# Finishing a mixture-of-experts block on one core: the residual added in DRAM for ten tiles and by VectorE for six

**Profile.** How to read it: one execution, slowest core, us unless ns; L and a number is a source line. 1 busy time by engine, 2 the same in 40 slices (tenths; PEclk the granted TensorE clock), 3 DMA queues, 4 the chain that set the end, 5 groups by cost and what they waited for, 6 DMA issues and landing times.

```text
span 527.9 us, 10790 instructions
## 1 busy us (share of the span) xinstructions
PE 450.2 (85%) x2672; PEld 288.2 (55%) x2673; DVE 353.6 (67%) x808; ACT 308.1 (58%) x697; POOL 275.0 (52%) x263
## 2 busy tenths in 40 slices
PE   4898689999999985799999999999999999998000
PEld 3777257676777753546555555555555555554000
DVE  0778689989999459625666666666666666666283
ACT  1699778877788655035555555555555555555040
POOL 4455689888899848303344333333333333432163
PEclk9999999999999998579999999999999999999555
DMA  6943243333233444041222222222222222232432
GB/s 248 371 142 120 80 149 108 104 121 103 92 115 110 124 137 160 20 130 32 40 42 40 40 40 40 40 40 40 40 39 41 39 41 39 39 47 24 133 115 83
DMA packets 35261, 46.26 MB, mean 88 GB/s; under 512 B 3297, under 2 KB 30754, under 8 KB 35106
## 3 DMA queue, kind: packets, MB, share of 16 engines
q1 hardware_dynamic: 26064, 33.82, 19.6%
q0 software_dynamic: 7536, 10.36, 12.2%
q10 hardware_dynamic: 1634, 1.75, 1.1%
HBM read 32.29 MB, written 11.53 MB: 83 GB/s over the span
## 4 chain that ended last, share of the span: by engine, by line
PE 54%; DVE 20%; DMA 7%; POOL 6%; issue 6%; ACT 5%; DVEq 0%; POOLq 0%; SPq 0%; ACTq 0%
PE PS L1350 18%; PE PS L1362 13%; PE PS L1340 7%; PE PS L1366 6%; DVE mx L865 3%; DVE rsum L889 2%; DVE AT L878 2%; DMA stage<-L_ffn_W 2%; PE PS L1198 2%; POOL WE L298 2%; PE PS L1135 2%; DMA acc_rows<-AT,sslot 2%; PE PS L1319 2%; DVE AT L982 2%; POOL AT L492 1%
## 5 line engine op out<-in xcount | busy, mean ns | idle before, releaser
L743 ACT ACTIVATE AT<-PS,b1T 128x128 f32<-128x128 f32 x312 | 88.5, 366 | 93.5 <-PE PS L1340 93.5
L1025 DVE SCALAR_TENSOR_TENSOR AT<-AT 128x512 f16<-128x512 f32 x78 | 54.1, 693 | 82.7 <-ACT AT L748 82.7
L1350 PE MATMUL PS<-WE,R 128*128 x468 | 109.2, 384 | 0.0
L567 POOL DMA_INDIRECT acc_rows<-AT,sslot x39 | 62.9, 1613 | 88.5 <-DVE AT L1053 88.5
L1362 PE MATMUL PS<-WE,AT 128*128 x312 | 103.7, 379 | 3.2 <-ACT AT L748 1.8
L1366 PE MATMUL PS<-WE,AT 128*128 x312 | 85.1, 273 | 0.4 <-DVE AT L1025 0.2
L546 POOL DMA_INDIRECT AT<-xn_rows,gslot x39 | 38.7, 993 | 89.0 <-DVE gslot L999 77.6
L298 POOL TENSOR_TENSOR WE<-stage,WE 128x1024 f16<-128x1024 f32 (+1 forms) x32 | 69.6, 2180 | 19.7 <-ACT stage L291 19.3
L1350 PEld LDWEIGHTS PS<-WE,R 128*128 128x128 f16 x468 | 46.2, 99 | 48.2 <-issue 2.7
L1036 DVE COPY AT<-PS 128x512 f32<-128x512 f32 x78 | 50.0, 682 | 6.2 <-PE PS L1350 5.8
L748 ACT ACTIVATE AT<-AT 128x512 f16<-128x512 f32 x78 | 49.1, 629 | 2.5
(11 more groups left out here) (172 smaller groups left out, 778.1 us busy)
## 6 DMA issues: line engine op xcount, KB each, us to landing
stage<-L_ffn_W SPq DMA_DIRECT2D x30, 512.0 KB, 3.6
X<-x SPq DMA_DIRECT2D x4, 512.0 KB, 12.8
xn_rows<-BUF SPq DMA_DIRECT2D x16, 128.0 KB, 1.7
XR<-BUF SPq DMA_DIRECT2D x16, 128.0 KB, 2.0
acc_rows<-XR SPq DMA_DIRECT2D x4, 512.0 KB, 3.6
AT<-acc_rows SPq DMA_DIRECT2D x4, 512.0 KB, 5.9
out<-X SPq DMA_DIRECT2D x4, 512.0 KB, 2.9
WE<-L_xattn_Wk SPq DMA_DIRECT2D x2, 512.0 KB, 6.9
```

Of the source, the lines that this page charges most:

```text
L567: pool.indirect_dma_start(acc_dram, bass.IndirectOffsetOnAxis(ap=scol[s], axis=0), ys[:, s, :], None, compute_op=ALU.add).then_inc(sc[s], 16)
L743: m = act.activation(g32[:, j, :], PS[:, 2 + h, P * (j % 4):P * (j % 4 + 1)], ACT.Gelu, bias=b1T[:, bass.ds(e * HC + j, 1)], scale=1 / W_S ...
L1025: dve.scalar_tensor_tensor(g16[:, 1, part, :].rearrange("p j n -> p (j n)"), g32[:, part, :].rearrange("p j n -> p (j n)"), H_SCALE, g16[: ...
L1350: m = pe.matmul(PS[:, h, :], xsT16[:, a, c, :], wp, start=(n == 0 and a == HIGH), stop=(n == 3))
```

**Starting point.**

- median of three runs: 530.38 us (529.75 to 531.59)
- the profiled execution, its own time: 529.65 us
- its span in the trace: 527.9 us
- attention and routing, to the first expert block: to about 228 us
- the expert loop, to the last scatter's landing: to 494.95 us
- the tail: 494.97 us to the end
- busy over the span: PE, DVE, ACT, POOL: 85%, 67%, 58%, 52%

**Computes.**

```python
x = x + tanh(g_xattn) * cross_attention(layernorm(x), ctx)      # 16 heads, 64 context rows
# second step, on flat = layernorm(x), 2048 x 256
probs = softmax(flat @ gate_W)                                  # 8 experts, top 2
out = 0.5 * gelu(flat @ shared_W + shared_b)
for e in range(8):
    h = gelu(flat @ W1[e] + b1[e])
    out = out + combine[:, e:e + 1] * (h @ W2[e] + b2[e])
out = (out - mean(out)) * rsqrt(var(out) + 1e-5) * gamma + beta
x = x + tanh(g_ffn) * out
```

**Change tried.** The tail works in five pieces, of 2, 4, 4, 4 and 2 tiles, instead of four pieces of four. For the first three pieces (ten tiles) the residual is added in DRAM: a DMA on SP's queue stores these ten tiles of `X` to `out` already in the routing stage, and in the tail GpSimd issues for each piece a DMA that adds the rows of `F` to those rows of `out` (`add_out_rows`, `accum_op=ALU.add`). For the fourth piece VectorE adds `X` (`residual`), the fifth is done by VectorE with `centre` and `finish`, and both are stored from `F`. GpSimd's additions of the tail are gone; its five powers remain. VectorE's order in the tail now takes the statistics of piece k, the scales of piece k - 1 and the gain of piece k - 2 in each turn. The broadcast of the second bias moves ahead of the fourth store of `acc_rows`.

```diff
@@ -31,7 +31,8 @@
 HC = HID // P
 JC = INNER // P
 
-LAST_BY_DVE = [0, 0, 0, 2]
+TAIL = [slice(0, 2), slice(2, 6), slice(6, 10), slice(10, 14), slice(14, 16)]
+ADDED_IN_DRAM = 3
 MTILES = (CHOICES * TOKENS + EXPERTS * (P - 1)) // P
 PAIRS = CHOICES * TILES
 BANK = 512
...
@@ -403,7 +404,11 @@
                     wait(sp, x2T_ready, i + 1)
                     sp.dma_start(at(XN2T, i), xn2T_b[v % 2][:, :, :].rearrange("p c n -> p (c n)")
                                  ).then_inc(st_x2T[v % 2], 16)
+            early = slice(0, TAIL[ADDED_IN_DRAM].start)
             for k in range(B):
+                if k == 1:
+                    sp.wait_ge(x_beta, early.stop)
+                    sp.dma_start(out_t[:, early, :], X[:, early, :]).then_inc(st_x, 16)
                 if k < 2:
                     q = QUARTERS * EXPERTS - 2 + k
                     low_written(sp, q - 2)
@@ -412,21 +417,21 @@
                 tiles = slice(TPB * k, TPB * (k + 1))
                 sp.wait_ge(z_gelu, TPB * (k + 1))
                 sp.dma_start(acc_rows[:, tiles, :], XN2T[:, tiles, :]).then_inc(st_acc[k], 16)
-            for k in range(2):
-                sp.wait_ge(st_acc[k], 16)
-            sp.dma_start(b2_bc, b2.rearrange("e n -> (e n)").partition_broadcast(P)
-                         .rearrange("p (e n) -> p e n", e=EXPERTS)).then_inc(ld_b2, 16)
+                if k == 2:
+                    for half in range(2):
+                        sp.wait_ge(st_acc[half], 16)
+                    sp.dma_start(b2_bc, b2.rearrange("e n -> (e n)").partition_broadcast(P)
+                                 .rearrange("p (e n) -> p e n", e=EXPERTS)).then_inc(ld_b2, 16)
             for s in range(2):
                 sp.wait_ge(sc[s], 16 * ((MTILES - s + 1) // 2))
-            for k in range(B):
-                sp.dma_start(F[:, TPB * k:TPB * (k + 1), :], acc_rows[:, TPB * k:TPB * (k + 1), :]
-                             ).then_inc(ld_f[k], 16)
-            for k in range(B):
+            for k, tiles in enumerate(TAIL):
+                sp.dma_start(F[:, tiles, :], acc_rows[:, tiles, :]).then_inc(ld_f[k], 16)
+            late = TAIL[ADDED_IN_DRAM:]
+            for k, tiles in enumerate(late):
                 sp.wait_ge(f_out, k + 1)
-                wait(sp, f_last, sum(LAST_BY_DVE[:k + 1]))
-                sp.dma_start(out_t[:, TPB * k:TPB * (k + 1), :], X[:, TPB * k:TPB * (k + 1), :]
-                             ).then_inc(st_out, 16)
-            sp.wait_ge(st_out, 16 * B)
+                sp.dma_start(out_t[:, tiles, :], F[:, tiles, :]).then_inc(st_out, 16)
+            sp.wait_ge(st_out, 16 * len(late))
+            sp.wait_ge(add_out, 16 * ADDED_IN_DRAM)
             sp.wait_ge(pad_acc, 16)
 
         @block.gpsimd
@@ -570,18 +575,17 @@
             mixture_steps(pool, mix)
 
 
-            def add_residual(k):
-                part = slice(TPB * k, TPB * (k + 1) - LAST_BY_DVE[k])
+            pool.wait_ge(st_x, 16)
+
+            def add_out_rows(k):
                 pool.wait_ge(f_gam, k + 1)
-                pool.tensor_tensor(X[:, part, :], X[:, part, :], F[:, part, :], ALU.add).then_inc(f_out, 1)
-
-            for k in range(B):
-                tiles = slice(TPB * k, TPB * (k + 1))
+                pool.dma_start(out_t[:, TAIL[k], :], F[:, TAIL[k], :], accum_op=ALU.add).then_inc(add_out, 16)
+
+            for k, tiles in enumerate(TAIL):
                 pool.wait_ge(f_ve, k + 1)
-                pool.tensor_tensor(rstd[:, tiles], nmr[:, tiles], mhalf[:, 0:TPB], ALU.pow).then_inc(f_pow, 1)
-                if k >= 1:
-                    add_residual(k - 1)
-            add_residual(B - 1)
+                pool.tensor_tensor(rstd[:, tiles], nmr[:, tiles], mhalf[:, tiles], ALU.pow).then_inc(f_pow, 1)
+                if 2 <= k < ADDED_IN_DRAM + 2:
+                    add_out_rows(k - 2)
 
         @block.scalar
         def _(act):
@@ -759,9 +763,9 @@
 
             mixture_steps(act, mix)
 
-            for k in range(B):
+            for k, tiles in enumerate(TAIL[:-1]):
                 act.wait_ge(f_rstd, k + 1)
-                for t in range(TPB * k, TPB * (k + 1) - LAST_BY_DVE[k]):
+                for t in range(tiles.start, tiles.stop):
                     m = act.activation(F[:, t, :], F[:, t, :], ACT.Identity, bias=nmr[:, t:t + 1],
                                        scale=rstd[:, t:t + 1])
                 m.then_inc(f_norm, 1)
@@ -1059,52 +1063,63 @@
             mixture_steps(dve, mix)
 
 
-            def own(k):
-                return range(TPB * (k + 1) - LAST_BY_DVE[k], TPB * (k + 1))
-
             def statistics(k):
-                tiles = slice(TPB * k, TPB * (k + 1))
+                tiles = TAIL[k]
                 dve.wait_ge(ld_f[k], 16)
-                for t in range(TPB * k, TPB * (k + 1)):
+                for t in range(tiles.start, tiles.stop):
                     m = dve.bn_stats(st[:, t, :], F[:, t, :])
                 link(m)
-                for t in range(TPB * k, TPB * (k + 1)):
+                for t in range(tiles.start, tiles.stop):
                     m = dve.bn_aggr(mv[:, t, :], st[:, t, :])
                 link(m)
                 dve.tensor_scalar(nmr[:, tiles], mv[:, tiles, 1], LN_EPS * ACC_SCALE ** 2, None, ALU.add
                                   ).then_inc(f_ve, 1)
-                for t in own(k):
-                    dve.scalar_tensor_tensor(F[:, t, :], F[:, t, :], mv[:, t, 0:1], tgam[:, :], ALU.subtract,
-                                             ALU.mult).then_inc(f_cen, 1)
 
             def scales(k):
 
-                tiles = slice(TPB * k, TPB * (k + 1))
+                tiles = TAIL[k]
                 dve.wait_ge(f_pow, k + 1)
                 dve.scalar_tensor_tensor(nmr[:, tiles], mv[:, tiles, 0], -1.0, rstd[:, tiles], ALU.mult, ALU.mult
                                          ).then_inc(f_rstd, 1)
 
+            def gain(k):
+                tiles = TAIL[k]
+                part = F[:, tiles, :]
+                dve.wait_ge(f_norm, k + 1)
+                dve.tensor_tensor(part, part, tgam[:, :].unsqueeze(1).to_broadcast([P, tiles.stop - tiles.start, D]),
+                                  ALU.mult).then_inc(f_gam, 1)
+
+            def centre(k):
+                for t in range(TAIL[k].start, TAIL[k].stop):
+                    dve.scalar_tensor_tensor(F[:, t, :], F[:, t, :], mv[:, t, 0:1], tgam[:, :], ALU.subtract,
+                                             ALU.mult).then_inc(f_cen, 1)
+
             def finish(k):
-                for t in own(k):
-                    dve.wait_ge(f_cen, sum(LAST_BY_DVE[:k + 1]))
-                    dve.wait_ge(x_beta, TILES)
-                    dve.scalar_tensor_tensor(X[:, t, :], F[:, t, :], rstd[:, t:t + 1], X[:, t, :], ALU.mult,
-                                             ALU.add).then_inc(f_last, 1)
-
-            def gain(k):
-                part = F[:, TPB * k:TPB * (k + 1) - LAST_BY_DVE[k], :]
-                n = TPB - LAST_BY_DVE[k]
-                dve.wait_ge(f_norm, k + 1)
-                dve.tensor_tensor(part, part, tgam[:, :].unsqueeze(1).to_broadcast([P, n, D]), ALU.mult
-                                  ).then_inc(f_gam, 1)
-
-            statistics(0)
-            for k in range(B):
-                scales(k)
-                if k + 1 < B:
-                    statistics(k + 1)
-                finish(k)
-                gain(k)
+                tiles = TAIL[k]
+                dve.wait_ge(f_cen, tiles.stop - tiles.start)
+                dve.wait_ge(f_pow, k + 1)
+                for t in range(tiles.start, tiles.stop):
+                    m = dve.scalar_tensor_tensor(F[:, t, :], F[:, t, :], rstd[:, t:t + 1], X[:, t, :], ALU.mult,
+                                                 ALU.add)
+                m.then_inc(f_out, 1)
+
+            def residual(k):
+                dve.wait_ge(f_gam, k + 1)
+                dve.tensor_tensor(F[:, TAIL[k], :], F[:, TAIL[k], :], X[:, TAIL[k], :], ALU.add).then_inc(f_out, 1)
+
+            last = len(TAIL) - 1
+            dve.wait_ge(x_beta, TILES)
+            for k in range(last + 1):
+                statistics(k)
+                if k == last:
+                    centre(k)
+                if k >= 1:
+                    scales(k - 1)
+                if k >= 2:
+                    gain(k - 2)
+            gain(last - 1)
+            residual(last - 1)
+            finish(last)
 
         @block.tensor
         def _(pe):
```

6 lines of the change are left out of this document (3 added, 3 removed).

**Forecast.** After the last scatter, a row of short steps bounds the kernel, with the last accumulating DMA setting the new end. Tail 4.0 plus broadcast 0.46 give 4.5 us off, a median of 525.9; range from 523.6, a little rounded down, to 529.2.

**After the run.** The kernel now needs 1.3% less time.

The change makes the kernel faster: a median of 522.88 us (520.46 to 525.53, four runs) against 530.28 (529.75 to 531.59, four runs), a ratio of 0.9869 with a 95% interval of 0.9832 to 0.9905. That is 7.4 us by the medians and 6.9 by the ratio, where I had forecast 4.5. The single executions of the changed kernel spread over 5 us; those of the kernel before spread just as far in later comparisons (527.37 to 533.76 over 23 runs).

What follows compares the result with a forecast made beforehand.

Steps and rivals of the forecast that it cites:

- Loads in five pieces: Tail: the first load, now two tiles, lands at 497.95 and the five by 504.6; VectorE could not start before 498.89.
- VectorE's walk: Tail: VectorE waits 1.0 us for ScalarE, ends at 515.85; stores land near 518.4, 5.7 us off by this side alone.
- GpSimd excluded from, and excluding, VectorE: Tail: without GpSimd's additions no 2.30 us instruction remains; only powers count, some 1.05 us, or 1.92 beside a gain.
- Writing an add: Tail: GpSimd's time per accumulating DMA, taken as 2.0 us for four tiles and 1.3 for two.
- Moving an add: Tail: transfer of a four-tile accumulating DMA, taken as 3.6 us, plus 1.03 neither writing nor moving.
- Which landing is last: Tail: the last accumulating DMA lands at 520.1, after the stores' 518.4, 4.0 us before the earlier 524.1.
- The end of the span: After the data ends, 3.8 us pass with no engine or DMA engine working; taken as fixed.
- The broadcast: Routing stage: moved ahead of the fourth store, the third gather starts 1.4 us sooner; gain 0.46 us, bounds 0 and 1.4.
- The early store: Routing stage: storing ten tiles of X delays a weight load by 3.9 us, covered by 6 us of slack; cost zero.
- Rival 1: Tail: adds are cheap (0.79 us to write, 3.1 to move), so the stores set the end; 524.5, chance 0.25.
- rivals 2 and 3: Tail: writing grows with rows, at the plain price (528.1, chance 0.18) or the accumulating price (534.5, chance 0.08).
- Rival 4: Tail: VectorE keeps GpSimd from writing the last add until its own last instruction at 515.85; 528.3, chance 0.06.

Runs made afterwards that it cites:

- E10: Kernel before, with the addition of tiles 12 and 13 moved from GpSimd to VectorE: median 526.77 us, ratio 0.9953 to the kernel before.
- e2: Changed kernel with the second bias's broadcast back behind the fourth store of sums: median 523.99 us, ratio 0.9869 to the kernel before.
- e3: Kernel before with only the second bias's broadcast moved one block sooner: median 528.65 us, ratio 0.9967 to the kernel before.
- e4: Kernel before with only the early store of ten tiles of X in the routing stage: median 530.55 us, ratio 0.9988.
- e12: Changed kernel with fourteen tiles added in DRAM by four accumulating DMAs instead of ten by three: median 525.58 us, ratio 0.9918 to the kernel before.

**Why the prediction was right in its direction and short in its size.**

- **Loads in five pieces.** VectorE was to start 6.74 us after the last scatter's issue; it took 6.69.
- **VectorE's walk.** Expected end 24.64 us after that scatter, measured 23.75; the wait for ScalarE before the last gain was there, 1.01 us. The loads were not the difference: the second statistics began 8.53 us after the scatter, where I had 8.49. The 0.9 us are gaps that I had put between instructions and that the trace doesn't have, each starting up to 0.1 us before the end of the one ahead of it.
- **GpSimd excluded from, and excluding, VectorE.** Right: no small instruction of VectorE was held. The powers of GpSimd took 1.45, 1.86 and 1.98 us beside gains, as assumed.
- **Writing an add.** 1.33 and 1.55 us, taken as 2.0 for 512 rows. The measured price lies between the two nearest rows, 0.79 and 1.55, and doesn't grow from 256 to 512; I had put too much on the rows. With this and VectorE's earlier gains, the third add was written 21.33 us after the scatter, where I had 23.14.
- **Moving an add.** 4.86 us from the end of writing to the landing of the third, 3.8 of it moving by my 1.03; taken as 3.6.
- **Which landing is last.** I let the adds be delayed by the stores and land last. It was the stores that took longer, by 1.5 us, and they landed last. After the last scatter's issue, the third add landed at 26.2 us where I had 28.9, and the second store at 28.3 where I had 27.2. Two misses of opposite sign leave the last landing at 28.3 against my 28.9, 4.6 us less than before instead of 4.0: that this term came out so near is luck.
- **The end of the span: the step that failed.** "I take these 3.8 us as fixed." They were GpSimd's drain behind an addition that ended at 521.14. The change frees GpSimd's end as well, and 2.3 us more come off, so the tail gives 6.9 where the sum had 4.0. The sum treated as fixed a term that the change itself moves. E10 shows the term by one moved instruction: 2.2 us off the tail of the kernel before, with the last landing only 0.5 us sooner.
- **The broadcast.** Right in the store's landing (2.9 us) and in the start of the gather. The size is open: 1.1 us by e2's median and 1.8 by e3's ratio, but the intervals include my 0.46. In e3's trace the gap behind the wait went as well, 0.5 us that the sum didn't have, and the gather's own landing, 2.7 to 4.4 us, was taken as fixed.
- **The early store.** Taken as zero; e4 leaves no room for more than 0.9 us.
- **The rivals.** None came true as described. Rival 1 is nearest (the stores set the last landing), at 524.5; rivals 2 and 3 rested on a price by rows, which 1.33 us for 256 rows and for 512 denies. Rival 4: the third add was written in 1.55 us against 1.33 for the first two, and 0.2 us is all that a hold there could have cost.
- **The signs.** The third add landed before the last store and not after it, and VectorE did wait 0.60 us for a load in the tail, which I had listed as a sign of being wrong. My own walk had that wait (499.1 to 499.7), so that sign was badly chosen.
- Of the 9.2 us between the two profiled executions some 1.2 (routing) and 1.1 (loop), less 1.2 before the routing stage, belong to neither: they are within what executions of one kernel differ by.

**What to carry to other kernels.**

Ask of the last microseconds of a span which engine they belong to. Here GpSimd's drain ended 3.3 to 3.8 or 6.5 to 6.6 us after its last instruction or landing, and where that was late it ended the program. So look whether GpSimd's last work can be earlier: one instruction moved off it gave 2.5 us here (0.14 to 0.80%). Moving work to DMA is worth trying in doses: none, six and ten tiles of sixteen gave ratios of 0.9841, 0.9777 and 0.9845, so most of the gain was there without any accumulating DMA. And removing a wait can give more than its length, since a gap behind it may go too: 0.46 and 0.50 us in e3.

**What was not expected of the hardware.**

- GpSimd's drain: 6.5 to 6.6 us behind the last instruction in five profiles without a DMA of its own in the tail, 3.3 to 3.8 us in nine with one, behind a power, a memset or a landing alike. The cause is open.
- An accumulating DMA of 512 rows took GpSimd 1.27 to 1.55 us, and one of 256 rows 1.33. The first, of 256 rows, landed 4.2 to 4.7 us after its issue; those of 512 rows behind it 5.8 to 6.4 for the second, 6.4 to 6.9 for the third and 8.1 for a fourth.
- Plain stores issued beside an accumulating DMA of 512 rows landed after 3.9 to 4.7 us, and 6.2 in e12, instead of 2.9.
